# Softmax division behind the value product, and rotary arithmetic on VectorE, in a four-layer attention and expert stack

### Which function is being tuned?

```python
# L, H, NH, NKV, HD = 4, 128, 16, 4, 64; sequence 1024, batch 2, float32
q = q * c + _rot_half(q) * sn
k = k * c + _rot_half(k) * sn
k = jnp.repeat(k, rep, axis=1)
v = jnp.repeat(v, rep, axis=1)
scores = jnp.einsum('bhqd,bhkd->bhqk', q, k) / jnp.sqrt(HD)
scores = scores + causal_bias
attn = jax.nn.softmax(scores, axis=-1)
out = jnp.einsum('bhqk,bhkd->bhqd', attn, v)
```

### Which lines change?

The rows are transposed undivided. Once per quad VectorE takes four reciprocals and copies them out to 128x256, each repeated over the 64 rows of its head; TensorE transposes that table into the PSUM region that later receives the quad's value product, and ScalarE copies it to SBUF. VectorE, in place of ScalarE, then takes the value product out of PSUM and multiplies it by the table. The flags that shared the rotary arithmetic between VectorE and GpSimd are gone from the slot table, whose slots and lags stay: all products and adds are VectorE's, all high parts ScalarE's.

```diff
-LAG_T, LAG_PV, LAG_O, LAG_DOWN = 3, 5, 6, 2
+LAG_RECIP, LAG_T, LAG_SPREAD, LAG_PV, LAG_O, LAG_DOWN = 1, 3, 3, 5, 6, 2
...
-    ("qk", 0, 0, 0): (-11, 2, 3, 4, 1, 1), ("qk", 0, 2, 0): (-9, 2, 3, 4, 1, 0),
+    ("qk", 0, 0, 0): (-11, 2, 3, 4), ("qk", 0, 2, 0): (-9, 2, 3, 4),
...
@@ GpSimd @@
-            def rotate(ev):
...
-                ev = side_at(k - 1)
-                if ev and ev[0] == "qk":
-                    rotate(ev)
@@ ScalarE @@
             def high(ev):
-                if high_by_pool(ev):
-                    return
...
-            def quad_out(n):
...
+            def spread_out(j):
+
+                act.wait_ge(s_rt, j + 1)
+                if j >= 2:
+                    act.wait_ge(s_oe, j - 1)
+                act.activation(r_out[:, j % 2, :, :], head_rows(j), ACT.Copy).then_inc(s_rw, 1)
@@ VectorE @@
-                ins = times_cosine(dve, ev)
-                if by_pool(ev) == 0:
-
-                    dve.wait_ge(s_swap[i % 2], 64 * (i // 2 + 1))
-                    ins = times_sine(dve, ev)
-                ins.then_inc(s_rc, 1)
+                times_cosine(dve, ev).then_inc(s_rc, 1)
+
+            def rotate(ev):
+                i = ITEM[ev]
+
+                dve.wait_ge(s_swap[i % 2], 64 * (i // 2 + 1))
+                times_sine(dve, ev).then_inc(s_rp, 1)
+
+                dve.wait_ge(s_rc, i + 1)
+                dve.wait_ge(s_rp, i + 1)
+                dve.tensor_tensor(item_of(ra, ev), item_of(ra, ev), item_of(rb, ev), ALU.add).then_inc(s_rs, 1)
...
-            def probabilities(n):
-                r = n % R_ROW
-
-                dve.wait_ge(s_e, n + 1)
-                dve.reciprocal(rrow[:, r:r + 1], rowsum[:, r:r + 1]).then_inc(s_r, 1)
-
-                dve.wait_ge(s_r, n + 1)
-                ap = prob[:, n % R_PROB, 0:UNITS[n][6] * P]
-                dve.tensor_scalar(ap, ap, rrow[:, r:r + 1], None, ALU.mult).then_inc(s_p, 1)
+            def row_recips(j):
+
+                dve.wait_ge(s_e, 4 * j + 4)
+                col = 4 * j % R_ROW
+                if j >= 1:
+                    dve.wait_ge(s_rt, j)
+                dve.reciprocal(rrow[:, 0:4], rowsum[:, col:col + 4]).then_inc(s_r, 1)
+
+                dve.wait_ge(s_r, j + 1)
+                dve.tensor_copy(r_wide[:, :].rearrange("p (h d) -> p h d", d=HD),
+                                rrow[:, 0:4].unsqueeze(2).to_broadcast([P, 4, HD])).then_inc(s_w, 1)
+
+            def quad_out(n):
+                j = n // 4
+                ring, col = out_of(n) % 2, UNITS[n][3] % CT * P
+
+                dve.wait_ge(s_rw, j + 1)
+                dve.wait_ge(s_pv, j + 1)
+                if out_of(n) >= 2:
+                    dve.wait_ge(s_side, SIDE[list(WO)[out_of(n) - 2]] + 1)
+                dve.tensor_tensor(o_t[:, ring, :, col:col + P],
+                                  head_rows(j), r_out[:, j % 2, :, :], ALU.mult).then_inc(s_oe, 1)
...
             for k in range(NS):
+                u = main_at(k - LAG_O, "unit")
+                if u and UNIT[u] % 4 == 3:
+                    quad_out(UNIT[u])
...
-                if main_at(k - 1, "unit"):
-                    probabilities(UNIT[main_at(k - 1, "unit")])
+                u = main_at(k - LAG_RECIP, "unit")
+                if u and UNIT[u] % 4 == 3:
+                    row_recips(UNIT[u] // 4)
...
                 for ev in items_at(k, 0):
                     multiply(ev)
+                for ev in items_at(k + 1, 1):
+                    rotate(ev)
@@ TensorE @@
             def transposes(n):
                 l, nk = UNITS[n][1], UNITS[n][6]
 
-                pe.wait_ge(s_p, n + 1)
+                pe.wait_ge(s_e, n + 1)
...
+            def spread(j):
+
+                pe.wait_ge(s_w, j + 1)
+                if j >= 1:
+                    pe.wait_ge(s_oe, j)
+                for p in range(2):
+                    ins = pe.transpose(head_rows(j)[:, p, :], r_wide[:, p * P:(p + 1) * P],
+                                       ident[:, :])
+                ins.then_inc(s_rt, 1)
...
                 pe.wait_ge(s_ev, last_chunk(n) + 1)
-                if j >= 1:
-                    pe.wait_ge(s_oe, j)
+                pe.wait_ge(s_rw, j + 1)
```

More of the change, by code:

```diff
@@ L369, in build @@
         bn = sb("bn", [P, 2, 6])
+        r_wide = sb("r_wide", [P, 2 * P])
+        r_out = sb("r_out", [P, 2, 2, P])
         R_ROW = 32
@@ L372, in build @@
         rowsum = sb("rowsum", [P, R_ROW])
-        rrow = sb("rrow", [P, R_ROW])
+        rrow = sb("rrow", [P, 4])
         pr = sb("pr", [P, NT, NE])
@@ L487, in build, with head_rows @@
         side_bank = bank(7)
+        def head_rows(j):
+            return ps_o[:, 0, j % 2 * 2 * P:(j % 2 + 1) * 2 * P].rearrange("p (a n) -> p a n", a=2)
         ps_scores = ps_s[:, :, :].rearrange("p a b -> p (a b)")
@@ L575, in build @@
         s_rp = sem("s_rp")
-        s_piece = sem("s_piece")
         s_rs = sem("s_rs")
@@ L584, in build @@
         s_r = sem("s_r")
-        s_p = sem("s_p")
+        s_w = sem("s_w")
+        s_rt = sem("s_rt")
+        s_rw = sem("s_rw")
         s_t = sem("s_t")
@@ L645, in times_sine @@
             return engine.tensor_tensor(item_of(rb, ev), item_of(rb, ev), item_table(ev, sin_own, sin_t), ALU.mult)
[L647 to L657, removed]
         def high_parts(ev):
@@ L870, in _ @@
                 root(i, tiles_done(i % (NT // 2)))
-            pieces = [0]
-            def rotate(ev):
[L875 to L890, removed]
-                if high_by_pool(ev):
[L893 to L901, removed]
             def add_expert(m):
@@ L1188, in _ @@
             for k in range(NS):
-                u = main_at(k - LAG_O, "unit")
-                if u and UNIT[u] % 4 == 3:
-                    quad_out(UNIT[u])
                 if side_at(k - 1):
@@ L1206, in _ @@
                     exponentials(UNIT[main_at(k, "unit")])
+                u = main_at(k - LAG_SPREAD, "unit")
+                if u and UNIT[u] % 4 == 3:
+                    spread_out(UNIT[u] // 4)
                 if side_at(k - 2) and side_at(k - 2)[0] == "rt":
@@ L1468, in multiply @@
                 i = ITEM[ev]
-                if by_pool(ev) == 2:
-                    return
                 dve.wait_ge(s_sf, SIDE[ev] + 1)
@@ L1484, in low @@
                 cols, b = slice(c * CW, (c + 1) * CW), query_slot(l, g, c)
[L1486 to L1489, removed]
+                dve.wait_ge(s_hi, ITEM[ev] + 1)
                 if what == 0:
@@ L1932, in times_values @@
                         ins = pe.matmul(
-                            ps_o[hh * HD:(hh + 1) * HD, 0, j % 2 * 2 * P:(j % 2 + 1) * 2 * P].rearrange(
-                                "p (a n) -> p a n", a=2),
+                            head_rows(j)[hh * HD:(hh + 1) * HD],
                             v_all[:, kt, g * HD:(g + 1) * HD], prob_t[:, j % 2, :, hh, kt, :],
@@ L1979, in _ @@
                     transposes(UNIT[u])
+                u = main_at(k - LAG_SPREAD, "unit")
+                if u and UNIT[u] % 4 == 3:
+                    spread(UNIT[u] // 4)
                 u = main_at(k - LAG_PV, "unit")
```

### What does the profiler show before the change?

One profiled execution on the slowest core, in us unless ns is written; L12 is line 12 of the kernel. 1 busy time (PEld: TensorE's weight loads), 2 busy tenths in 40 slices (PEclk: granted clock), 3 DMA queues, 4 the chain that ended last, 5 costly groups with the idle time before them and its releaser, 6 DMA issues.

```text
span 1452.3 us, 25557 instructions; the slowest of 8 cores (1434.4 to 1452.3 us)
## 1 busy us (share of the span) xinstructions
PE 1288.7 (89%) x8363; PEld 980.6 (68%) x8371; DVE 1085.8 (75%) x2252; ACT 988.9 (68%) x2434; POOL 422.7 (29%) x368
## 2 busy tenths in 40 slices
PE   6896588899999988898999998788899999977987
PEld 3664466677777875666777787666677778865666
DVE  7556899987874579999877547999987774556954
ACT  3453576887875657687787756777778775645764
POOL 6142535210201363432120025444310101354401
PEclk9687799999999998999999999999999999998997
DMA  5000111100101121110010022211100101121100
GB/s 171 1 1 19 49 45 39 37 24 20 27 10 33 56 79 57 42 44 27 19 32 8 18 59 73 70 46 35 39 21 18 32 12 35 56 68 33 42 15 26
DMA packets 36225, 55.86 MB, mean 38 GB/s; under 512 B 7808, under 2 KB 17024, under 8 KB 35584
## 3 DMA queue, kind: packets, MB, share of 16 engines
q1 hardware_dynamic: 36096, 54.23, 13.4%
HBM read 32.05 MB, written 0.13 MB: 22 GB/s over the span
## 4 chain that ended last, share of the span: by engine, by line
PE 56%; DVE 24%; issue 10%; ACT 5%; POOL 4%; DMA 0%; SPq 0%; ACTq 0%; POOLq 0%; DVEq 0%
PE ps_o L1932 11%; PE ps_t L1918 9%; PE ps_s L1895 7%; DVE negmax L1505 6%; PE ps_s L1897 5%; DVE arena L1516 5%; PE ps_t L1968 4%; DVE qs L1498 3%; PE ps_s L1801 3%; PE ps_s L1802 2%; PE ps_s L1803 2%; DVE arena L641 2%; PE ps_o L1859 2%; ACT arena L1127 2%; PE ps_t L1751 1%
## 5 line engine op out<-in xcount | busy, mean ns | idle before, releaser
L1505 DVE TENSOR_REDUCE negmax<-ps_s 128x1 f32<-128x1024 f32 (+7 forms) x416 | 319.3, 767 | 103.9 <-PE ps_s L1902 93.5
L1127 ACT ACTIVATE arena<-ps_s,negmax 128x1024 f32<-128x1024 f32 (+7 forms) x416 | 318.2, 765 | 113.8 <-DVE negmax L1505 109.8
L1111 ACT ACTIVATE arena<-ps_t 128x512 f32<-128x512 f32 (+3 forms) x624 | 291.2, 507 | 60.3 <-PE ps_t L1918 59.2
L1918 PE MATMUL ps_t<-ident,arena 128*128 128x128 f32 x1920 | 289.8, 280 | 44.4 <-DVE arena L1516 39.2
L1895 PE MATMUL ps_s<-k_hi,qs 128*128 128x512 f32 (+2 forms) x624 | 255.8, 410 | 29.7 <-ACT arena L1127 20.5
L1516 DVE TENSOR_SCALAR arena<-arena,rrow 128x1024 f32<-128x1024 f32 (+7 forms) x416 | 269.6, 648 | 14.7
L1918 PEld LDWEIGHTS ps_t<-ident,arena 128*128 128x128 f32 x1920 | 212.1, 143 | 58.7 <-DVE arena L1516 50.3
L1932 PE MATMUL ps_o<-arena 128*64 128x256 f32 x1920 | 231.3, 386 | 0.0
L645 POOL TENSOR_TENSOR arena<-arena,sin_t 128x512 f32<-128x512 f32 x77 | 107.3, 1394 | 399.6 <-DMA arena<-arena 397.4
L1897 PE MATMUL ps_s<-k_lo,qs 128*128 128x512 f32 (+2 forms) x624 | 218.0, 356 | 0.0
L1895 PEld LDWEIGHTS ps_s<-k_hi,qs 128*128 128x128 f32 x624 | 120.7, 193 | 91.0 <-issue 72.0
(11 more groups left out here) (224 smaller groups left out, 1972.7 us busy)
## 6 DMA issues: line engine op xcount, KB each, us to landing
arena<-arena SPq DMA_DIRECT2D x328, 64.0 KB, 2.0
arena<-w_gate_up SPq DMA_DIRECT2D x56, 256.0 KB, 2.6
wqkv<-w_attn SPq DMA_DIRECT2D x28, 192.0 KB, 2.3
arena<-w_down SPq DMA_DIRECT2D x4, 1024.0 KB, 5.0
wo<-w_o SPq DMA_DIRECT2D x28, 128.0 KB, 2.1
wlay<-w_layer SPq DMA_DIRECT2D x4, 133.0 KB, 5.3
hT<-u_feat SPq DMA_DIRECT2D x2, 256.0 KB, 3.7
x<-u_tok SPq DMA_DIRECT2D x1, 512.0 KB, 6.8
```

The source lines that it names most:

```text
L1111: act.activation(prob_t[:, quad, p, hh, k0:k1, :], ps_t[:, ch % 2, 0:(k1 - k0) * P].rearrange("p (k n) -> p k n", n=P), ACT.Copy).then_inc ...
L1127: act.activation(prob[:, n % R_PROB, 0:w], scores_of(n, 0, w), ACT.Exp, bias=negmax[:, n % R_ROW:n % R_ROW + 1], accum_out=rowsum[:, n % R ...
L1505: dve.tensor_reduce(negmax[:, n % R_ROW:n % R_ROW + 1], scores_of(n, 0, UNITS[n][6] * P), AX.X, ALU.max, negate=True).then_inc(s_m, 1)
L1918: ins = pe.transpose(ps_t[:, ch % 2, k % CT * P:(k % CT + 1) * P], prob[:, n % R_PROB, k * P:(k + 1) * P], ident[:, :])
```

### What were the times without the change?

| | us |
|---|---|
| median of three runs | 1448.88 (1447.68 to 1495.11) |
| the profiled execution | 1454.03 |
| its span on the slowest core | 1452.3 |
| TensorE busy | 1288.7 (89%) |
| VectorE busy | 1085.8 (75%) |
| ScalarE busy | 988.9 (68%) |
| GpSimd busy | 422.7 (29%) |
| reciprocals of row sums, VectorE, 416 of 154 ns | 64.1 |
| value products (line 1932), TensorE, 1920 | 231.3 |

### What happened to the run time?

New time over old: 0.9627, so faster.

The changed kernel took 1396.08 us (median of 10, 1388.32 to 1414.69) against 1448.13 us for the kernel before (median of 10). The ratio is 0.9627, 95% interval 0.9597 to 0.9658: 3.7% faster. In some executions of every kernel here four cores show a lower granted clock and the time is longer (in the one of 1414.69 us 0.93 to 0.95, against 0.97 on the others); ratios compare the other executions. The profiled execution took 1397.25 us, its slowest core 1395.2 us.

The account below looks back on a forecast made before the run. The prediction took TensorE to be close to the bound in attention: 45 us of its waits go, against 31 to 58 us of added transposes, middle 35; net -10 us, 1439 us, range 1412 to 1468.

Parts of the forecast that it names:

- The step that failed on the side of the gain: Attention: of TensorE's waits on VectorE and what it delays, about 85 us, 45 go, 39.2 of them for the scaling.
- VectorE's share of the stretch: In a stretch of attention's narrower half, VectorE is busy 92 of 100 us, TensorE 90; the two trade waits.
- the price of the table: 208 added TensorE transposes cost 31 to 58 us, middle 35; paid in full in the wide half, hidden in the narrow.
- The 96% busy share of TensorE in the wide half: In a wide-half stretch TensorE is busy 124.7 of 130 us, so has no idle time to hide transposes.
- What moved to VectorE: VectorE gains about 105 us of reciprocals, copies and multiplies per quad, and about 115 us of rotary products and adds.
- The three steps per quad on VectorE: A small reciprocal, a 128x256 copy and a 128x256 multiply: about 1.0 us x 104 = 105 us.
- 110 us lighter: VectorE's net load falls some 110 us, mostly inside attention, after losing 269.6 us of scaling and 64 of reciprocals.
- The swap transfers: A rotary item whose swap transfer was only just issued can hold in-order VectorE a microsecond or two; few have short lags.
- The way to a slower kernel: Transposes cost full 280 ns (+58 us), stalled VectorE saves only 25 us: 1482 us; chance of over 2% slower 0.14.

### Why was the prediction wrong?

The prediction was 1439 us (1412 to 1468), a gain of 10; the kernel took 1396 us instead of 1448. In what follows a narrow half is the 64 units of a layer with 1 to 4 key tiles, a wide half the 64 with 5 to 8, and mean span the mean over the eight cores of a profiled execution (1442.8 us before, 1388.9 after).

**What the cause is.** In the narrow halves of attention VectorE set the pace: busy 99.2 of 110.1 us in layer 1, with its row maxima, which the exponentials and so all later steps need, queued behind scalings. The change took 144 us of busy time from it (1085.8 to 941.7), and ScalarE's waits for row maxima fell from 109.8 to 30.7 us in the whole kernel. The narrow halves fell from 328.1 to 291.8 us and the last layer's attention from 94.4 to 87.0, 44 of the 54 us of mean span gained. Two kernels separate the load from the wait. With the scaling cut to 32 columns but the transposes still waiting for it, the narrow halves fell by 22 us. With every scaling still made (of at most 768 columns) and only the wait removed, they fell by 5 us, ScalarE still waited 103.8 us for maxima, and the kernel took 1448.2 us, no measurable gain (ratio 0.9974, 0.9938 to 1.0011).

Two terms of the prediction's sum failed: the gain was taken too small, and for the wrong reason, and the cost too large. Of the miss of 43 us, 25 to 30 lie in the cost, by the numbers below.

**The step that failed on the side of the gain** is the sum "of the waits of TensorE in attention on VectorE ... about 85 us, I expect 45 to go". The kernel gained about 60 there: that is an estimate, the 53.9 us of mean span gained in all and the 5 to 10 that the table costs. The sum counted named waits of TensorE, 39.2 us of them for the scaling. That wait did go, but it was a symptom: taken away by itself, in the kernel that writes the scaled rows to a scratch tile, it gives way to a wait of the transposes for ScalarE of 22.1 us. The gain had to be read from VectorE's share of the stretch, which the prediction quoted for a part of it (92 of 100 us) and then did not use.

**The step that failed on the side of the cost** is the price of the table. The prediction took 31 to 58 us, middle 35, for the 208 transposes and said that the wide half pays them in full and the narrow half hides them. They were busy for 40.2 us, 0.19 us each, and cost 5 to 10 us: without them the mean span fell from 1388.9 to 1378.5 us in the profiled executions, and from 1386.3 to 1380.8 us averaged over several. The place was wrong too: without them the three wide halves were 1.3 us shorter and the three narrow ones 5.5. The 96% busy share of TensorE in the wide half was no proof that it had no room; waits for ScalarE of 15.8 and 10.1 us without the table shrank to 9.5 and 4.4 us with it.

**What moved to VectorE was sized about right, what it got back was missed.** The three steps per quad on VectorE (reciprocals, their copy to 128x256, the product at the end) came to 92 us against the 105 predicted, and a sine product to 0.70 against 0.65 us. But the prediction had VectorE 110 us lighter and it was 144, since it left out that GpSimd's operations lengthen VectorE's. With the rotary work moved and nothing else, VectorE took on some 115 us of it and its total rose by 12.5. In the timeline of the kernel before:

```profile
565.44 0.42 DVE L1516 TENSOR_SCALAR arena<-arena,rrow 128x384 f32<-128x384 f32 x1
...
566.61 1.80 POOL L901 TENSOR_TENSOR arena<-arena 128x512 f32<-128x512 f32 x1 [2.95 <-DVE arena L641]
...
567.39 1.23 DVE L1516 TENSOR_SCALAR arena<-arena,rrow 128x384 f32<-128x384 f32 x1
```

The same scaling takes 0.42 us alone and 1.23 us beside the add. The Trainium skill, in "SBUF — State Buffer", section "Who interferes with whom", states that a tensor-scalar operation in one of its two-port modes, or one with two SBUF inputs, can be held up by a GpSimd operation on the port pair that they share, and that on this chip a reduction never is; the trace agrees, with 384-column scalings of 726 ns on average before and 421 with the rotary work moved, and 384-column maxima, which read PSUM, of 550 and 551 ns. The Trainium skill, in "Perfetto Trace Analysis", section "Optimizing Scalar/DVE Operations", warns that moving work between these two engines might not help; here moving it back to the busier engine, by itself, made the kernel 0.8% faster (ratio 0.9919, 0.9880 to 0.9958).

**The two parts of the change pay together.** Mean spans: the rotary part alone (arithmetic moved from GpSimd, scalings kept) -9.7 us, the division part alone (no scalings, GpSimd keeps its share) -38.6 us, both -53.9 us. With the division part alone and GpSimd's rotary operations thinned to 32 columns, VectorE's low parts (64x512 subtractions) went from 849 to 688 ns and the mean span from 1404.2 to 1375.0 us, on another chip. So the rotary part does remove an interference of GpSimd with VectorE; how much of the time that gives back, and how much comes from a shorter rotary chain, stays open. VectorE's busy total alone does not tell: with the division part alone it was busy 73.9 of 99.2 us in the narrow half of layer 1, with both parts 79.2 of 96.0, more work in less time, while ScalarE's waits for maxima there fell from 10.2 to 6.2 us.

**The clock was not counted.** Before, TensorE's granted clock was 0.92 in the narrow half of layer 1 on one core and 0.95 on another, that is at the lower of its levels (1.2 against 2.4 GHz) for part of the time, and the half took 110.1 and 108.0 us; in layer 2, 0.98 went with 105.8 us. After, it was 1.00 in that half, where TensorE is busy 87.8 of 96.0 us. A line through the narrow halves of layers 1 and 2 on all eight cores before (16 points, correlation 0.84) gives 104.9 us at full clock and 0.63 us more for each microsecond of length times missing clock. That product fell from 18.8 to 1.9 us over the three halves (mean of the cores), so I estimate 0.63 x 16.9 = 11 of their 36 us as the clock's. I take it for a consequence of the smaller waits and not for a cause beside them; no run isolates it.

**What held.** The swap transfers did not stall VectorE: it waited 4.9 us in all before its 80 full-width sine products. The way to a slower kernel did not come about, as both of its conditions failed, the full 280 ns per transpose and a VectorE that gives back what it saved.

### What carries over to other kernels?

When two engines look near their limits in a stretch, take the stretch by itself and ask which one's queue holds the step that starts the others' work; a named wait tells where its pace shows, and removing that wait alone may give nothing. Price the work moved off GpSimd by what VectorE's other SBUF operations get back, comparing their mean lengths with the shortest of the same shape. And do not charge added TensorE work in full because its busy share is 96%: look for waits on other engines that it can fill, and if the term decides the forecast, time a kernel without that work.

### What did the runs show of the hardware?

- A 128x32 scaling of VectorE took 0.24 us with GpSimd idle and 0.95 us when a GpSimd operation of 1.44 us was under way, ending with it. So cutting 416 scalings to 32 columns brought their mean only from 648 to 383 ns.
- A 128x512 rotary product or add on SBUF took VectorE 0.69 to 0.72 us on average once GpSimd's rotary work was gone (a cosine product 0.89 us beside it), and GpSimd 1.32 to 1.39 us.
- In a stretch where the profile showed TensorE busy 163.8 of 169.9 us (96%), 32 more transposes of 0.19 us, 6.2 us, raised its busy time by 2.7 us and the length by 0.3 us (170.2), as the pair of kernels with and without the table shows.
